# Expert stage: blocks of three tiles, y given back tile by tile, bias added by VectorE

### What is the reference?

```python
probs = softmax(xf @ gate_w + gate_b)
top2_vals, top2_idx = jax.lax.top_k(probs, 2)
cw = zeros((N, E)).at[arange(N)[:, None], top2_idx].add(top2_vals)   # N = 6250, E = 8

def step(acc, params):                       # w1: 256 x 512, w2: 512 x 256
    w1, bb1, w2, bb2, we = params
    h = gelu(xf @ w1 + bb1)
    y = h @ w2 + bb2
    return acc + we[:, None] * y
```

### What does the change do?

A block has three tiles (384 rows) in place of four. `leave` writes `y` tile by tile, each tile waits for its own scatter of the block before, and GpSimd starts a tile's scatter when that tile is written. The bias of the second layer no longer goes through TensorE: it is loaded once, spread over all partitions (1 MB), ScalarE multiplies it by the row's weight into `share`, and VectorE adds it as it takes the weighted sum out of PSUM. The parts of the bias that VectorE and GpSimd prepared fall away. In PSUM each product keeps whole banks, so `px` and `p1` are used in part. The division by the block's length becomes a shift, a product and a shift.

```diff
-XB = 512
+XB = 3 * P
...
-        b2f = a.sb("b2f", [64, NE * D])
-        b2hi = a.sb("b2hi", [64, NE * D], F32R)
-        b2parts = a.sb("b2parts", [P, NE, D], F32R)
-        onef = a.sb("onef", [P, P])
-        one = a.sb("one", [P, P], F32R)
+        b2 = a.sb("b2", [P, NE, D])
+        share = a.sb("share", [P, XT, D])
...
-        pt = px[:].rearrange("p b n -> p (b n)").rearrange("p (c n) -> p c n", c=DC)
-        p1 = a.ps("p1", [P, HC, XB])
-        p2 = a.ps("p2", [P, XT, D])
+        pt = px[:, :, :XB]
+        p1 = a.ps("p1", [P, HC, 512])
+        p2 = a.ps("p2", [P, 4, D])
...
             def add(m):
-                pool.wait_ge(y_done, m + 2)
-                pool.sem_inc(y_seen, 1)
                 for t in range(XT):
+                    pool.wait_ge(y_done, m * XT + (t + 2))
+                    pool.sem_inc(y_seen, 1)
                     nc.gpsimd.indirect_dma_start(
                         out=out, out_offset=bass.IndirectOffsetOnAxis(ap=index[:, t:t + 1], axis=0),
-                        in_=y[:, t, :], in_offset=None, compute_op=ALU.add).then_inc(y_out, 16)
-
-                pool.wait_ge(y_out, m * (16 * XT) + 16 * XT)
-                pool.sem_inc(y_free, 1)
+                        in_=y[:, t, :], in_offset=None, compute_op=ALU.add).then_inc(y_out[t], 16)
+
+                for t in range(XT):
+                    pool.wait_ge(y_out[t], m * 16 + 16)
+                    pool.sem_inc(y_free[t], 1)
...
-            act.dma_start(b2f[0:1, :], b2).then_inc(consts_in, 16)
-            act.dma_start(b2f[32:33, :], b2).then_inc(consts_in, 16)
             weights(0)
             weights(1)
             act.dma_start(b1c[:], b1).then_inc(consts_in, 16)
-            act.wait_ge(consts_in, 48)
+            act.dma_start(b2[:], b2_rows[0].rearrange("(e d) -> e d", d=D).partition_broadcast(P)).then_inc(b2_in, 16)
+            act.wait_ge(consts_in, 16)
             act.wait_ge(table_done, 1)
...
+                act.wait_ge(ranked, m + 1)
+                act.wait_ge(y_done, m * XT + 1)
+                for t in range(XT):
+                    last = nc.scalar.activation(share[:, t, :], b2[:, e, :], ACT.Identity, scale=weight[:, t:t + 1])
+                last.then_inc(share_done, 1)
+
             round_x(0)
+            act.wait_ge(b2_in, 16)
...
-            def bias_parts():
-                chain(nc.vector.memset(onef[:], 1.0))
-                nc.vector.tensor_copy(one[:], onef[:])
-                dve.wait_ge(consts_in, 48)
-                dve.wait_ge(parts_zero, 1)
-                for row in (0, 32):
-                    last = nc.vector.tensor_copy(b2hi[row:row + 1, :], b2f[row:row + 1, :])
-                chain(last)
-                flat = b2parts[:].rearrange("p e d -> p (e d)")
-                nc.vector.tensor_copy(flat[0:1, :], b2f[0:1, :])
-                nc.vector.tensor_tensor(flat[32:33, :], b2f[32:33, :], b2hi[32:33, :].bitcast(F32), ALU.subtract)\
-                    .then_inc(parts_done, 1)
-
...
             def leave(m):
                 dve.wait_ge(l2_done, m + 1)
-                dve.wait_ge(y_free, m + 1)
-                nc.vector.tensor_copy(index[:], behind_f[:, :, 3])
-                nc.vector.tensor_tensor(y[:], p2[:], weight[:].unsqueeze(2).broadcast_to([P, XT, D]), ALU.mult)\
-                    .then_inc(y_done, 1)
+                dve.wait_ge(share_done, m + 1)
+                for t in range(XT):
+
+                    dve.wait_ge(y_free[t], m + 1)
+                    nc.vector.tensor_copy(index[:, t:t + 1], behind_f[:, t, 3:4])
+                    nc.vector.scalar_tensor_tensor(out=y[:, t, :], in0=p2[:, t, :], scalar=weight[:, t:t + 1],
+                                                   in1=share[:, t, :], op0=ALU.mult, op1=ALU.add).then_inc(y_done, 1)
...
-                nc.vector.tensor_tensor(weight[:], weight[:], part[:], ALU.add)
+                nc.vector.tensor_tensor(weight[:], weight[:], part[:], ALU.add).then_inc(ranked, 1)
...
-                        mm(p1[:, j, :], hi, xhi[:, c, :], start=c == 0, stop=False)
-                        mm(p1[:, j, :], hi, xlo[:, c, :], start=False, stop=False)
-                        last = mm(p1[:, j, :], lo, xhi[:, c, :], start=False, stop=c == DC - 1)
+                        mm(p1[:, j, :XB], hi, xhi[:, c, :], start=c == 0, stop=False)
+                        mm(p1[:, j, :XB], hi, xlo[:, c, :], start=False, stop=False)
+                        last = mm(p1[:, j, :XB], lo, xhi[:, c, :], start=False, stop=c == DC - 1)
                     last.then_inc(l1_done, 1)
                 turn(m + 1)
-                pe.wait_ge(y_done, m + 1)
-                for half in range(2):
-                    mm(p2[:, half * 2:half * 2 + 2, :], one[:],
-                       b2parts[:, e, :].unsqueeze(1).broadcast_to([P, 2, D]), start=True, stop=False)
+                pe.wait_ge(y_done, m * XT + 1)
                 for j in range(HC):
                     pe.wait_ge(glo_done, m * HC + j + 2)
                     for t in range(XT):
-                        end = j == HC - 1 and t % 2 == 1
+
+                        begin, end = j == 0 and t % 2 == 0, j == HC - 1 and (t % 2 == 1 or t == XT - 1)
                         hi, lo = (v[:, j, t * P:(t + 1) * P] for v in (ghi, glo))
-                        mm(p2[:, t, :], hi, w2hi[u][:, j, :], start=False, stop=False)
-                        mm(p2[:, t, :], hi, w2lo[u][:, j, :], start=False, stop=False)
-                        last = mm(p2[:, t, :], lo, w2hi[u][:, j, :], start=False, stop=end)
+                        mm(p2[:, t, :], hi, w2hi[u][:, j, :], start=begin, stop=False, skip_group_check=True)
+                        mm(p2[:, t, :], hi, w2lo[u][:, j, :], start=False, stop=False, skip_group_check=True)
+                        last = mm(p2[:, t, :], lo, w2hi[u][:, j, :], start=False, stop=end, skip_group_check=True)
                 last.then_inc(l2_done, 1)
             turn(0)
-            pe.wait_ge(parts_done, 1)
```

More of the change, by code:

```diff
@@ L1055, in _, with experts @@
                 step(k, k % 2, k // 2, 32 * ((k + 1) // 2 + 1))
-def experts(nc, fill, lists, out, w1, b1, w2, b2):
+def experts(nc, fill, lists, out, w1, b1, w2, b2_rows):
     with ExitStack() as ctx:
@@ L1100, in experts @@
         px = a.ps("px", [P, 2, 512])
-        pt = px[:].rearrange("p b n -> p (b n)").rearrange("p (c n) -> p c n", c=DC)
-        p1 = a.ps("p1", [P, HC, XB])
-        p2 = a.ps("p2", [P, XT, D])
+        pt = px[:, :, :XB]
+        p1 = a.ps("p1", [P, HC, 512])
+        p2 = a.ps("p2", [P, 4, D])
         consts_in = a.sem("consts_in")
+        b2_in = a.sem("b2_in")
         zero_done = a.sem("zero_done")
         ident_done = a.sem("ident_done")
-        parts_zero = a.sem("parts_zero")
-        parts_done = a.sem("parts_done")
+        ranked = a.sem("ranked")
+        share_done = a.sem("share_done")
         table_done = a.sem("table_done")
@@ L1125, in experts @@
         y_seen = a.sem("y_seen")
-        y_out = a.sem("y_out")
-        y_free = a.sem("y_free")
+        y_out = [a.sem(f"y_out{t}") for t in range(XT)]
+        y_free = [a.sem(f"y_free{t}") for t in range(XT)]
         prep = a.sem("prep")
@@ L1197, in _ @@
                                     pattern=[[-1, P]], channel_multiplier=1).then_inc(ident_done, 1)
-            nc.gpsimd.memset(b2parts[:].bitcast(F32), 0.0).then_inc(parts_zero, 1)
-            pool.sem_inc(y_free, 1)
+            for t in range(XT):
+                pool.sem_inc(y_free[t], 1)
             pool.wait_ge(table_done, 1)
             def add(m):
-                pool.wait_ge(y_done, m + 2)
-                pool.sem_inc(y_seen, 1)
                 for t in range(XT):
+                    pool.wait_ge(y_done, m * XT + (t + 2))
+                    pool.sem_inc(y_seen, 1)
                     nc.gpsimd.indirect_dma_start(
                         out=out, out_offset=bass.IndirectOffsetOnAxis(ap=index[:, t:t + 1], axis=0),
-                        in_=y[:, t, :], in_offset=None, compute_op=ALU.add).then_inc(y_out, 16)
-                pool.wait_ge(y_out, m * (16 * XT) + 16 * XT)
-                pool.sem_inc(y_free, 1)
+                        in_=y[:, t, :], in_offset=None, compute_op=ALU.add).then_inc(y_out[t], 16)
+                for t in range(XT):
+                    pool.wait_ge(y_out[t], m * 16 + 16)
+                    pool.sem_inc(y_free[t], 1)
             for e in range(NE):
@@ L1241, in body @@
                     act.wait_ge(glo_done, m * HC + 1)
-                    nc.scalar.activation(g[:, j, :], p1[:, j, :], ACT.Gelu, bias=b1c[:, e, j:j + 1])\
+                    nc.scalar.activation(g[:, j, :], p1[:, j, :XB], ACT.Gelu, bias=b1c[:, e, j:j + 1])\
                         .then_inc(gelu_done, 1)
                 round_x(m + 1)
+                act.wait_ge(ranked, m + 1)
[3 more added lines that the diff above has]
+                last.then_inc(share_done, 1)
             round_x(0)
+            act.wait_ge(b2_in, 16)
```

(10 more changed lines are left out.)

### Where does the old version spend its time?

The page is one execution under the profiler, slowest core; times in us unless marked ns, Lnnn a source line. Parts: engine busy times, 40 slices in busy tenths (PEclk is TensorE's granted clock), DMA queues, the critical chain, the costliest instruction groups (busy, mean ns, idle before and its releaser), DMA issues. The chain is left out here.

```text
span 1768.9 us, 35785 instructions
## 1 busy us (share of the span) xinstructions
PE 1564.4 (88%) x11530; PEld 1313.2 (74%) x11531; DVE 1301.8 (74%) x2314; ACT 1052.0 (59%) x1411; POOL 1073.8 (61%) x1022
## 2 busy tenths in 40 slices
PE   0699999999999999999999985998721999999896
PEld 0588888888888888888888873666521888888785
DVE  7688888888888888888888871667634666665664
ACT  4788888888888888888888861232200333334332
POOL 4577777777777777777777750064661454544554
PEclk9999999999999999999999997999855999999998
DMA  7666666566566665666665634253323455664554
GB/s 262 191 152 158 156 152 161 153 156 159 152 159 155 152 162 153 156 158 152 159 156 152 164 90 146 84 190 125 119 83 118 99 102 87 125 114 84 99 114 63
DMA packets 124519, 246.30 MB, mean 139 GB/s; under 512 B 21523, under 2 KB 80022, under 8 KB 123704
## 3 DMA queue, kind: packets, MB, share of 16 engines
q0 software_dynamic: 59104, 131.08, 31.2%
q1 hardware_dynamic: 57952, 105.08, 22.4%
q10 hardware_dynamic: 7418, 9.62, 1.8%
HBM read 200.34 MB, written 45.36 MB: 139 GB/s over the span
## 5 line engine op out<-in xcount | busy, mean ns | idle before, releaser
L376 POOL DMA_INDIRECT edge_ghs<-scaled_h,edge_src x784 | 752.1, 959 | 272.2 <-issue 238.6
L577 PE MATMUL edge_p<-edge_w2f,edge_hid 128*128 128x256 f32 x1568 | 355.7, 380 | 0.0
L577 PEld LDWEIGHTS edge_p<-edge_w2f,edge_hid 128*128 128x128 f32 x1568 | 299.7, 191 | 49.2 <-issue 0.3
L1206 POOL DMA_INDIRECT out<-exp_y,exp_index x116 | 193.2, 1666 | 228.1 <-DVE exp_y L1313 194.1
L458 DVE SCALAR_TENSOR_TENSOR edge_p<-edge_p,edge_ghs 128x1024 f32<-128x1024 f32 x196 | 241.6, 1233 | 111.4 <-ACT edge_p L402 111.4
L402 ACT ACTIVATE edge_p<-edge_p 128x1024 f32<-128x1024 f32 x196 | 197.6, 1008 | 170.6 <-PE edge_p L581 100.7
L465 DVE TENSOR_TENSOR edge_mlo<-edge_p,edge_mhi 128x1024 f16<-128x1024 f32 x196 | 238.9, 1219 | 11.3 <-ACT edge_mhi L408 11.1
L579 PE MATMUL edge_p<-edge_w2hi,edge_hhi 128*128 128x256 f32 x784 | 238.4, 304 | 0.0
L580 PE MATMUL edge_p<-edge_w2lo,edge_hhi 128*128 128x256 f32 x784 | 219.1, 279 | 0.0
L581 PE MATMUL edge_p<-edge_w2hi,edge_hlo 128*128 128x256 f32 x784 | 218.9, 279 | 0.0
L408 ACT ACTIVATE edge_mhi<-edge_p 128x1024 f16<-128x1024 f32 x196 | 200.0, 1020 | 3.1 <-DVE aggr L485 3.1
(11 more groups left out here) (200 smaller groups left out, 3301.4 us busy)
## 6 DMA issues: line engine op xcount, KB each, us to landing
edge_x<-in_rbf SPq DMA_DIRECT2D x196, 256.0 KB, 4.6
exp_rows<-lists SPq DMA_DIRECT2D x30, 520.0 KB, 4.2
edge_ghs<-scaled_h,edge_src POOLq DMA_INDIRECT x784, 2.9
node_x<-in_x SPq DMA_DIRECT2D x7, 896.0 KB, 5.4
node_h<-scaled_h SPq DMA_DIRECT2D x7, 896.0 KB, 9.8
out<-node_x SPq DMA_DIRECT2D x7, 896.0 KB, 4.3
norm_x<-in_x SPq DMA_DIRECT2D x3, 1536.0 KB, 14.4
scaled_h<-norm_x SPq DMA_DIRECT2D x3, 1536.0 KB, 5.1
```

Source lines behind the costliest of these rows:

```text
L376: nc.gpsimd.indirect_dma_start(out=ghs[u][:, t, :], out_offset=None, in_=scaled_h, in_offset=bass.IndirectOffsetOnAxis(ap=src[:, column:co ...
L577: last = mm(out, hid[:, c, edge], w2f[:, c, :], start=False, stop=end)
L1206: nc.gpsimd.indirect_dma_start(out=out, out_offset=bass.IndirectOffsetOnAxis(ap=index[:, t:t + 1], axis=0), in_=y[:, t, :], in_offset=None ...
```

### What were the times without the change?

| | |
|---|---|
| time, median of 3 runs | 1764.87 us (1764.66 to 1769.75) |
| profiled execution | 1770.62 us, span 1768.9 us |
| busy: TensorE, VectorE, ScalarE, GpSimd | 1564.4, 1301.8, 1052.0, 1073.8 us |
| `y` written (L1313) | 29 times, 1218 ns each |
| scatter of a tile (L1206) | 116 times, 1666 ns each |
| Gelu (L1242) | 116 times, 689 ns each |
| load of a block's rows | 30 times, 520 KB, 4.2 us to landing |
| start of the first and the last `y` | 1381.5 and 1752.2 us |

### What was predicted before the run?

In the expert stage, the last 400 us of 1768.9, TensorE and the way out alternate as limit. Savings of 17 us in blocks, 5 at the start and 2 in the tail sum to 24, 23 kept: 1742 us, between 1722 and 1769.

### Did it help?

Run time stayed within half a per cent, down by 0.35%.

The changed kernel takes 1761.03 us against 1766.75 us for the kernel before (each the median of 18 runs): a ratio of 0.9965, 95% interval 0.9954 to 0.9976. It is faster, but by about 6 us where 23 were forecast. The profiled execution has a span of 1760.0 us, 8.9 us less than the profiled execution of the kernel before.

What follows compares the result with a forecast made beforehand.

Steps and rivals of the forecast that it cites:

- TensorE's block falls from 12.60 to 9.10 us: Expert stage, TensorE's loop: without 0.47 us of bias products, three quarters of the rest remain, 9.10 us per block.
- The way out (`y`, scatters, landing) falls to 10.4 us or less, and blocks come to 9.4 us: Expert stage: one scatter start (1.96 us) and 2.0 us before the first scatter go from 14.39; 9.4 taken per block.
- The chain over VectorE and ScalarE: Expert stage: weights, three bias rows and three sums make a longer chain, estimated at about 9 us per block.
- 37 blocks in place of 29: Expert stage: 2 x 6272 rows make 32.7 blocks of 384, half-empty ends about 4 more.
- I leave 23 us for changes of expert: Expert stage: 23 us added to 348 for 371; before, some 23 us were lost to scatters and changes of expert.
- 5 us from the bias parts that stood ahead of the first product: Start of the stage: bias parts ahead of the first product, from 1359.15 to 1366.36, fall away, saving 5 us.
- 2 us from the tail, which loses one scatter: End of the kernel: the tail loses one scatter, saving 2 us.
- the 348 forecast: Expert stage: 37 blocks at 9.4 us make 348 us, before changes of expert; previously 29 x 12.60 = 365.
- The strongest way to the slower side: Expert stage: late landings meet loads, the way out limits every block at 11 us, total 1777 us; slower given 0.13.

### Why was the prediction wrong in size?

The main cause of the small gain: the weights of the next expert came late, and six changes of expert cost 52.3 us beyond their blocks, where 23 us had been left for them. ScalarE asks for these weights behind its own last step on a block, and the change put the bias rows there, which wait for nearly the last work of VectorE in the block. VectorE, which takes its work in order, then stood still for 28.9 us, and TensorE behind it. With the loads asked for one expert earlier, and nothing else changed, the changed kernel took 1726.16 us in place of 1761.03, a ratio to the kernel before of 0.9754 in place of 0.9965. The same edit in the kernel before brought nothing (0.9996). With the bias rows left out (so that the second layer's bias is not added), the loads started 7.3 us ahead of the end of VectorE's work on `y` instead of 2.75, VectorE's wait for weights was gone, and the time was 1741.36 us.

Point by point, by the profiles of before and after:

- *TensorE's block falls from 12.60 to 9.10 us.* Right: 9.02 us.
- *The way out (`y`, scatters, landing) falls to 10.4 us or less, and blocks come to 9.4 us.* Right in direction, a little too dear: `leave` waited for scatters 0.5 us in all, before 63.1 us, and blocks within an expert took 9.16 us. The chain over VectorE and ScalarE, taken at 9 us, came out level with TensorE's: VectorE's `y` waited last for the bias rows in 4 blocks, and in 26 once the weights were asked for earlier, where the blocks took 9.29 us.
- *37 blocks in place of 29.* There were 36.
- *"I leave 23 us for changes of expert."* This is the step that failed. The 23 us were taken over from what scatters and changes of expert together had cost before, as if a change of expert kept its price. Before, the interval over a change took 12.74 us and the one ahead of it 14.56, so a change cost 2.1 us beyond two blocks of 12.60 in which TensorE leads, 12.6 us at the six changes. All that was lost between the first scatters of the first and the last block came to 370.66 - 28 x 12.60 = 17.9 us, not 23. In the changed kernel the six changes cost 52.3 us: 28.9 us of VectorE waiting for weights, and the rest, 23 us, is put down to the split itself (3.6 us each) and the low clock behind the stall (a mean of 0.72 in 12 us, where it is 1.00 in ordinary blocks); no run takes these two apart. With the weights asked for one expert earlier 6 x 2.6 = 16 us of the 52.3 stayed. The diff shows the cause: the line that asks for weights stands behind the blocks of an expert in ScalarE's program, and the change put a new wait at the end of each block. The prediction costed the bias rows for the loop of blocks and did not ask what comes after them in ScalarE's order.
- *5 us from the bias parts that stood ahead of the first product.* Right, a little small: the first product starts 7.0 us earlier.
- *2 us from the tail, which loses one scatter.* Nothing: from the last block's first scatter to the end it is 14.5 us, before 14.6.

The sum by the profiles: the first scatter comes 10.9 us earlier (the start, and a shorter first block), the blocks from first to last take 2.1 us more (372.80 against 370.66), the tail is 0.1 shorter: 8.9 us. That there was a gain at all owes something to luck: 36 blocks of 9.16 us make 330 us in place of the 348 forecast, 18 us that hid part of the 29 us by which the changes of expert were too cheap in the forecast. With the weights in time, the change brought more than the 23 us forecast: 1726.16 us against 1768.33 for the kernel before, measured beside it.

With the weights asked for one expert earlier, the changes of expert took 36 us less by the profiles, the other blocks 4 us more, and the span was 32.9 us shorter (1727.1 against 1760.0); the medians lie 1761.03 - 1726.16 = 35 us apart.

The strongest way to the slower side, scatters that stay the limit in every block at about 1777 us, did not come about in the changed kernel. It is close to what blocks of three tiles alone do: with `y` still written whole and the bias still on TensorE, that kernel took 1778.94 us, and `leave`, which writes `y`, waited 109.0 us for scatters in 29 of 36 blocks. Four tiles with the rest of the change took 1767.64 us (ratio 0.9997), but weights came late there too, 19.4 us; what that half is worth with weights in time was not measured.

The Trainium skill, page "DMA: Bandwidth & Descriptors", section "Issuing engines are not separate DMA queues", says that transfers started by different engines run on the same 16 DMA engines and interleave. The trace agrees as far as it goes: at the change of expert near 1533 us of the changed kernel, two loads of weights, a load of rows, a store of zeros and the scatters are under way together, and the second load of weights took 8.56 us to land, where the median of its eight is 6.7.

### What carries over to other kernels?

When work is added to an engine that also starts transfers, look at what it starts behind that work: a new wait in its order delays every transfer that stands after it, though the engine itself has time to spare. Price a change of phase by itself (here: of expert); a gain in the loop shortens the time in which the loads for the next phase were hidden. Loads whose buffer is free long before should be asked for then, not just ahead of their use. And look at where the wait for them stands: here VectorE stopped for weights that TensorE would not use before the next change of expert, and held up the block that was due.

### What did the runs show of the hardware?

A stall of TensorE was followed by a lower clock. In the changed kernel, after TensorE had stood still for 6.4 us at a change of expert, the granted clock was 0.50 (1.2 GHz) from 1546 to 1552 and 1.00 (2.4 GHz) from 1554 on, a mean of 0.72 over the 12 us from 1546. With the weights asked for one expert earlier, TensorE stood still for 2.3 us at the same change, for a load of rows, and the 12 us behind it had a mean of 0.86, as this line of that kernel's table by stretch shows (its third number from the end is the clock):

```profile
1526.00:1538.00 12.00, 11.64 (x75) 11.55 (x76) 9.81 (x29) 5.80 (x10) 4.82 (x4) 0.86 0.55 111
```
